# Attention in a fused transformer block: scores and maxima in turns, other work in single pieces

### Which function is being tuned?

```python
# x: (8, 512, 256); 16 heads of 16; latent 64; 16 experts, each takes 512 rows
h = _layernorm(x, axis=-1) * (1 + ca) + sa
x = x + ga * _L0_attn_ref(h, ...)
h = _layernorm(x, axis=-1) * (1 + cb) + sb
x = x + gb * _L0_ffn_ref(h, ...)

# _L0_attn_ref
logits = jnp.einsum('bthl,bsl->bhts', q_lat, latent_k) / math.sqrt(l)
logits = jnp.where(causal[None, None], logits, jnp.float32(-1e+30))
attn = jax.nn.softmax(logits, axis=-1)
ctx_lat = jnp.einsum('bhts,bsl->bhtl', attn, latent_v)
heads = jnp.einsum('bhtl,hld->bthd', ctx_lat, v_up)
out = heads.reshape(b, t, h * d) @ Wout.T

# _L0_ffn_ref
scores = jax.nn.sigmoid(h @ gate_w.T)
topk_score, topk_ids = jax.lax.top_k(scores.T, cap)
# 16 gated experts on the gathered rows, scattered back, and a shared gated layer
```

### Which lines change?

On TensorE the four score matmuls of a head and the four maxima matmuls (of the same head one unit later) are issued in turns, score blocks in the order 2, 1, 3, 0 and maxima blocks 1, 2, 0, 3; ScalarE's two exponentials and VectorE's maxima follow the new order of banks. `put_max` comes right behind heads 0 and 4, and waits for one bank of the next maxima. Behind the head come its pieces of other work, spread over the eight heads, with other banks. Heads are normalised at the unit after next, output projections and what hangs on them move to other heads, and the scores of a batch come a batch later. ScalarE writes the transposed maxima twice, the second time as float32 (NMf), and VectorE reads that instead of MB. The loops over heads of ScalarE, VectorE, GpSimd and the queue, and the first windows of the feed-forward part, are moved to match TensorE's; they are left out below. In them VectorE takes a head's maxima ahead of its other pieces, GpSimd masks a head first, and `normalise(u - 2)` stands where `normalise(u - 1)` did.

```diff
-BANK = {"v0": 0, "q0": 1, "k0": 0, "h2a": 0, "q1": 1, "k1": 0, "h2b": 1, "v1": 0, "outa": 1, "hTa": 1, "outb": 0,
-        "hTb": 0, "sc": 1, "p0": 0, "p1": 1, "h0": 1, "h1": 0, "s0": 1, "o0": 0, "o1": 1, "h2": 0, "h3": 1, "s1": 0}
+BANK = {"sc": 0, "q0": 0, "k0": 1, "q1": 1, "k1": 0, "h2a": 0, "v0": 1, "v1": 1, "h2b": 0, "hTa": 0, "hTb": 0, "outa": 1,
+        "outb": 0, "p0": 0, "p1": 1, "s2": 1, "h0": 1, "h1": 0, "s0": 1, "o0": 0, "o1": 1, "h2": 0, "h3": 1, "s1": 0}
...
-        def maxima(u, k):
+        def maxima(u, k, pair=None):
             base, n = 64 * (u % 2), n_head(u, k)
             if k % 4 == 0:
                 e.wait_ge(c_stack[2 * (u % 2) + k // 4], 96 * (u // 2 + 1))
-            for bank, blocks in ((0, (3,)), (1, (2, 0)), (2, (1,))):
-                if n:
-                    e.wait_ge(d_mx, 3 * (n - 1) + bank + 1)
-                else:
+            for j, i in enumerate((1, 2, 0, 3)):
+                if n and j != 2:
+                    e.wait_ge(d_mx, 3 * (n - 1) + (1, 2, None, 3)[j])
+                elif n == 0 and j == 0:
                     e.wait_ge(d_w, 3)
-                if bank == 2 and free["mb2"]:
+                if j == 0 and free["mb2"]:
                     e.wait_ge(*free["mb2"])
                     free["mb2"] = None
-                for i in blocks:
-                    o, w = MSPAN[i]
-                    m = e.matmul(MB[:, o:o + w], QS[base:base + 48, k, i * 128:(i + 1) * 128],
-                                 KS[base:base + 48, k, 0:w], start=True, stop=True)
-                m.then_inc(p_mx, 1)
+                o, w = MSPAN[i]
+                m = e.matmul(MB[:, o:o + w], QS[base:base + 48, k, i * 128:(i + 1) * 128],
+                             KS[base:base + 48, k, 0:w], start=True, stop=True)
+                if j != 1:
+                    m.then_inc(p_mx, 1)
+                if pair:
+                    next(pair, None)
         def put_max(u, half):
             e.wait_ge(d_nm2, 2 * u + half + 1)
-            last = n_head(u, 7) if half else n_head(u, 3)
-            if 3 * last + 3 < 3 * 8 * NU:
-                e.wait_ge(d_mx, 3 * (n_head(u + 1, 0) if half else n_head(u, 4)) + 3)
+            if u + 1 < NU or half == 0:
+                e.wait_ge(d_mx, 3 * (n_head(u + 1, 0) if half else n_head(u, 4)) + 1)
             e.transpose(MB[0:32, 1280:1408], NM2[:, half, :], ident).then_inc(p_mt, 1)
-            free["mb2"] = (d_nm, 2 * u + half + 1)
+            free["mb2"] = (a_nm, 2 * u + half + 1)
         def main(u, k):
             base, n = 64 * (u % 2), n_head(u, k)
             if k % 4 == 0:
                 e.wait_ge(c_nm[k // 4], 16 * (u + 1))
-            for bank, blocks in ((0, (0,)), (1, (1, 3)), (2, (2,))):
+            for j in (2, 1, 3, 0):
                 if n == 0:
                     e.wait_ge(a_rows, 1)
-                elif bank < 2:
-                    e.wait_ge(a_p, 2 * (n - 1) + bank + 1)
-                for j in blocks:
-                    o, w = SPAN[j]
-                    m = e.matmul(LB[:, o:o + w], KS[base:base + 50, k, j * 128:(j + 1) * 128],
-                                 QS[base:base + 50, k, 128 * j:512], start=True, stop=True)
-                if bank != 1:
+                elif j in (2, 0):
+                    e.wait_ge(a_p, 2 * (n - 1) + (2 if j == 0 else 1))
+                o, w = SPAN[j]
+                m = e.matmul(LB[:, o:o + w], KS[base:base + 50, k, j * 128:(j + 1) * 128],
+                             QS[base:base + 50, k, 128 * j:512], start=True, stop=True)
+                if j in (3, 0):
                     m.then_inc(p_mm, 1)
+                yield
...
             b, odd = u // 2, u % 2
             new, new2, old, old2 = b + 1 < NB, b + 2 < NB, 1 <= b, 2 <= b
             for k in range(8):
-                if k == 1:
+                scored = main(u, k)
+                next(scored)
+                if u + 1 < NU:
+                    maxima(u + 1, k, scored)
+                for _ in scored:
+                    pass
+                if k == 0:
                     put_max(u, 1)
-                if k == 5 and u + 1 < NU:
+                if k == 4 and u + 1 < NU:
                     put_max(u + 1, 0)
-                if not odd:
-                    if k == 1 and new:
-                        vproj(b + 1, 0, "v0")
-                    if k == 3 and new:
-                        qk(b + 1, 0, 0, "q0")
-                        qk(b + 1, 0, 1, "k0")
-                    if k == 6 and new:
-                        qk(b + 1, 1, 0, "q1")
-                    if k == 7 and new:
-                        qk(b + 1, 1, 1, "k1")
-                    if k == 5 and old2:
-                        h2T(b - 2, 0, "h2a")
-                    if k == 7 and old2:
-                        h2T(b - 2, 1, "h2b")
-                else:
-                    if k == 1 and new:
-                        vproj(b + 1, 1, "v1")
-                    if k == 2 and old:
-                        outproj(b - 1, 0, "outa")
-                    if k == 3 and new2:
-                        hT(b + 2, 0, "hTa")
-                    if k == 3 and old:
-                        outproj(b - 1, 1, "outb")
-                    if k == 4 and new2:
-                        hT(b + 2, 1, "hTb")
-                    if k == 7 and old2:
-                        scores(b - 2, "sc")
-                main(u, k)
-                if (u, k) == (0, 4):
-                    e.wait_ge(d_w, 4)
-                    e.wait_ge(d_gate, 1)
-                if u + 1 < NU:
-                    maxima(u + 1, k)
                 if k in (4, 5):
                     pv(u, 0, k - 4)
                 if k in (0, 1) and u:
                     pv(u - 1, 1, k)
+                if (u, k) == (0, 4):
+                    e.wait_ge(d_w, 4)
+                    e.wait_ge(d_gate, 1)
+                if not odd:
+                    if k in (1, 2) and new:
+                        qk(b + 1, 0, k - 1, ("q0", "k0")[k - 1])
+                    if k == 3 and b >= 3:
+                        scores(b - 3, "sc")
+                    if k in (6, 7) and new:
+                        qk(b + 1, 1, k - 6, ("q1", "k1")[k - 6])
+                else:
+                    if k == 1 and old2:
+                        h2T(b - 2, 0, "h2a")
+                    if k in (2, 3) and new:
+                        vproj(b + 1, k - 2, f"v{k - 2}")
+                    if k == 3 and old2:
+                        h2T(b - 2, 1, "h2b")
+                    if k in (5, 6) and new2:
+                        hT(b + 2, k - 5, ("hTa", "hTb")[k - 5])
+                    if k in (6, 7) and old:
+                        outproj(b - 1, k - 6, ("outa", "outb")[k - 6])
...
-            if w == 3:
+            if w == 1:
+                scores(NB - 3, "s2")
+            if w == 4:
+                outproj(NB - 1, 0, "o0")
+                outproj(NB - 1, 1, "o1")
+            if w == 5:
                 h2T(NB - 2, 0, "h0")
                 h2T(NB - 2, 1, "h1")
                 scores(NB - 2, "s0")
-            if w == 4:
-                outproj(NB - 1, 0, "o0")
-                outproj(NB - 1, 1, "o1")
...
-            e.activation(NMh[half][:], MB[0:32, 1280:1408], ACT.Copy, scale=-1.0).then_inc(a_nm, 1)
+            e.activation(NMh[half][:], MB[0:32, 1280:1408], ACT.Copy, scale=-1.0)
+            e.activation(NMf[half][:], MB[0:32, 1280:1408], ACT.Copy, scale=-1.0).then_inc(a_nm, 1)
...
             e.wait_ge(p_mm, 2 * n + 1)
             if n >= NP:
                 e.wait_ge(p_pv, (n - NP) // 4 + 1)
+            e.activation(P[n % NP][:, 512:1280], LB[:, 512:1280], ACT.Exp).then_inc(a_p, 1)
+            e.wait_ge(p_mm, 2 * n + 2)
             e.activation(P[n % NP][:, 0:512], LB[:, 0:512], ACT.Exp).then_inc(a_p, 1)
-            e.wait_ge(p_mm, 2 * n + 2)
-            e.activation(P[n % NP][:, 512:1280], LB[:, 512:1280], ACT.Exp).then_inc(a_p, 1)
...
-            for bank, blocks in ((0, (3,)), (1, (2, 0)), (2, (1,))):
-                e.wait_ge(p_mx, 3 * n + bank + 1)
+            for bank, blocks in ((2, (1,)), (1, (2, 0)), (0, (3,))):
+                e.wait_ge(p_mx, 3 * n + 3 - bank)
...
             e.scalar_tensor_tensor(out=NMx[half][:], in0=NMh[half][:].bitcast(F32), scalar=PC[0:32, 0:1],
-                                   in1=MB[0:32, 1280:1408], op0=ALU.mult, op1=ALU.subtract).then_inc(d_nm, 1)
+                                   in1=NMf[half][:], op0=ALU.mult, op1=ALU.add).then_inc(d_nm, 1)
...
```

More of the change, by code:

```diff
@@ L132, in block_program @@
     NM2 = at("NM2", 225600, [128, 2, 32])
+    NMf = [at(f"NMf{i}", 225856 + 512 * i, [32, 128]) for i in range(2)]
     NMh = [at(f"NMh{i}", 186144 + 512 * i, [32, 128], F32R) for i in range(2)]
@@ L366, in sync_program @@
                 if not odd:
-                    if b >= 2 and k == 0 and b + 2 < NB:
+                    if b >= 2 and k == 2:
+                        store_x2(b - 2)
+                    if b >= 2 and k == 5 and b + 2 < NB:
```

(174 more changed lines are left out.)

### What did one profiled run look like?

One profiled execution on the slowest core, in us unless ns is written; L12 is line 12 of the kernel. 1 busy time (PEld: TensorE's weight loads), 2 busy tenths in 40 slices (PEclk: granted clock), 3 DMA queues, 4 the chain that ended last, 5 costly groups with the idle time before them and its releaser, 6 DMA issues.

```text
span 1296.0 us, 21609 instructions
## 1 busy us (share of the span) xinstructions
PE 1167.2 (90%) x7422; PEld 912.2 (70%) x7422; DVE 867.7 (67%) x2206; ACT 595.0 (46%) x1053; POOL 641.0 (49%) x680
## 2 busy tenths in 40 slices
PE   4788988888888888999979899999999999999997
PEld 3455655555555544788767788888888888888886
DVE  5676666686766664567776677766677777766662
ACT  2245555565565556332214445544444445444442
POOL 4123354454546345622232565655655655666554
PEclk9778988898999978999988999999999999999998
DMA  5835465746665563467443545455454445565531
GB/s 159 98 50 104 68 133 85 165 95 149 132 119 122 100 142 145 165 208 197 151 152 118 119 133 143 122 148 152 119 131 135 117 139 131 138 152 121 137 96 17
DMA packets 102076, 165.46 MB, mean 128 GB/s; under 512 B 18120, under 2 KB 67784, under 8 KB 99920
## 3 DMA queue, kind: packets, MB, share of 16 engines
q1 hardware_dynamic: 86544, 137.86, 41.9%
q0 software_dynamic: 14336, 25.70, 10.3%
q10 hardware_dynamic: 1088, 0.52, 0.2%
HBM read 103.97 MB, written 34.13 MB: 107 GB/s over the span
## 4 chain that ended last, share of the span: by engine, by line
PE 39%; POOL 21%; issue 18%; DVE 10%; DMA 7%; ACT 3%; SPq 2%; ACTq 0%; POOLq 0%; DVEq 0%
POOL HTl L1636 11%; PE LB L763 6%; PE MB L763 6%; PE UB L612 5%; PE XB L504 4%; DVE junk L1168 4%; POOL out_y L1684 4%; PE LB L504 4%; PE MB L504 4%; PE UB L504 4%; POOL XG L1643 3%; PE LB L597 3%; PE MB L574 2%; DMA rdD<-D 2%; DMA XT<-hD 2%
## 5 line engine op out<-in xcount | busy, mean ns | idle before, releaser
L1636 POOL TENSOR_TENSOR HTl<-HF,HTh 128x512 fp32r<-128x512 f32 x160 | 223.0, 1399 | 250.3 <-ACT HTh L970 250.0
L1168 DVE CUSTOM_DVE_ANT_0 junk<-MB,MK 128x512 bf16<-128x512 f32 (+3 forms) x512 | 219.4, 486 | 42.9 <-PE MB L574 42.0
L1558 POOL TENSOR_SCALAR_AFFINE_SELECT P<-P 128x256 f32<-128x256 f32 x256 | 100.1, 417 | 148.2 <-ACT P L910 148.1
L597 PE MATMUL LB<-QS,KS 50*128 50x512 f32 (+3 forms) x512 | 130.8, 365 | 30.3 <-ACT P L908 21.1
L574 PE MATMUL MB<-KS,QS 48*128 48x512 f32 (+3 forms) x512 | 140.2, 380 | 8.9 <-DVE wol L1145 2.5
L970 ACT ACTIVATE HTh<-HF 128x512 fp32r<-128x512 f32 x160 | 100.4, 627 | 89.0 <-DVE HF L1436 89.0
L1684 POOL DMA_INDIRECT out_y<-EO,IDX x64 | 106.7, 1667 | 69.2 <-DVE EO L1521 63.7
L597 PEld LDWEIGHTS LB<-QS,KS 50*128 50x128 f32 x512 | 87.8, 193 | 74.1 <-issue 26.4
L977 ACT ACTIVATE SIL<-LB,gbT 128x512 f32<-128x512 f32 x64 | 43.8, 685 | 186.9 <-PE LB L504 186.9
L612 PE MATMUL UB<-P,V 128*32 128x512 f32 (+3 forms) x1024 | 104.2, 533 | 8.0 <-POOL P L1558 8.0
L763 PE MATMUL LB<-WDh,HTh 128*128 128x256 f32 x320 | 94.3, 295 | 18.4 <-POOL HTl L1636 18.4
(11 more groups left out here) (265 smaller groups left out, 2997.7 us busy)
## 6 DMA issues: line engine op xcount, KB each, us to landing
WR<-in_gw SPq DMA_DIRECT2D x16, 1024.0 KB, 7.6
WR<-in_uw SPq DMA_DIRECT2D x16, 1024.0 KB, 4.9
WR<-in_dw SPq DMA_DIRECT2D x16, 1024.0 KB, 5.5
QS<-ST SPq DMA_DIRECT2D x96, 128.0 KB, 4.3
KS<-ST SPq DMA_DIRECT2D x96, 128.0 KB, 5.3
hD<-h SPq DMA_DIRECT2D x8, 1024.0 KB, 5.3
XT<-hD SPq DMA_DIRECT2D x8, 1024.0 KB, 9.6
X<-in_x SPq DMA_DIRECT2D x8, 512.0 KB, 6.5
```

The costliest lines, as they stand in the source:

```text
L597: m = e.matmul(LB[:, o:o + w], KS[base:base + 50, k, j * 128:(j + 1) * 128], QS[base:base + 50, k, 128 * j:512], start=True, stop=True)
L1168: m = e.tensor_tensor_reduce(junk[:, o:o + w], MB[:, o:o + w], MK[:, 512 - w:512], 1.0, -3e38, ALU.add, ALU.max, NM[:, k // 4, 4 * (k % 4) ...
L1636: e.tensor_tensor(HTl[:, slot, :], HF[i][:], HTh[:, slot, :].bitcast(F32), ALU.subtract).then_inc(g_ht, 1)
```

### How long did it take before?

| | before |
|---|---|
| time, median of 3 runs | 1301.99 us |
| time of the profiled execution | 1297.74 us |
| its span | 1296.0 us |
| TensorE matmul busy | 1167.2 us (90%) |
| VectorE busy | 867.7 us (67%) |
| GpSimd busy | 641.0 us (49%) |
| ScalarE busy | 595.0 us (46%) |

### Did it help?

Faster: a run takes 4.7% less time than it did.

The change made the kernel faster: 1236.91 us (median of four runs, 1234.27 to 1243.31) against 1300.87 us before, a ratio of 0.9527 with a 95% interval of 0.9487 to 0.9567. The last product with P starts at 456.9 us instead of 518.4 us, so 61.5 us came off the attention. Behind it the kernel needs 779.4 us (1236.3 - 456.9) instead of 777.6 (1296.0 - 518.4).

A forecast was written before the change was run, and what follows sets the result against it. TensorE was taken to set the pace of the attention part (80 to 520 us); 32 + 10 - 9 - 2 = 31 us off, counted as 34 with the clock, from 1302: likeliest 1268 us, range 1240 to 1298.

The forecast's parts named there:

- Scores and maxima in turns: Attention: taking turns pairs more score and maxima matmuls; a sixth of 128 heads saves 1 us each, 21 us, half counted: 10.
- TensorE's waits: Attention: waits for exponentials, UB copy, maxima ahead of the transpose and masks, about 48 us; two thirds expected to go: 32.
- The transpose behind its head: Attention: the transpose follows straight behind its head and waits for VectorE, perhaps 0.3 us in 31 cases, 9 us more at most.
- The moved scores: Scores of one batch move behind the attention, costing about 2 us.
- The clock: Attention: TensorE's granted clock (0.91, 0.93) may rise with fewer gaps; 0.01 is worth about 4 us; total off goes from 31 to 34.
- One piece of other work behind each head: Attention: nearly every head followed by other work, one reason for 32 us less waiting; a head behind such work runs paired.

### Why the prediction missed, and where the time came from

**The main cause.** The attention ended 61.5 us earlier, and the largest part that a run shows comes from ScalarE's order: a head now finds its score banks (LB) and maxima banks (MB) free more often when TensorE reaches it. Before, ScalarE's exponentials were queued behind copies that wait for other engines: the normalised heads (39.3 us of idle time) and the projected v (12.3 us). So LB came free late. Moving just these two copies behind the next exponentials in the old kernel (and GpSimd's half of the normalised heads with them) took it from about 1301 to 1275.64 us (ratio 0.9810, interval 0.9734 to 0.9886, which is 15 to 35 us): some 25 us, two fifths of the gain, are shown to come from that. A further 21 us came when the exponentials and maxima in that kernel were cut to 64 columns, which frees LB and MB sooner. The change does not shorten them; that run shows what banks held too long cost in the old order, not which of its moves undid it. The source of the last 17 us stays open. That run still had three waits on TensorE that the new kernel has hardly or not at all: 23.0 us for VectorE's maxima, held up behind the copy of the normalised heads, which had moved by only one head and still waited 62.4 us for GpSimd (the new kernel has 2.6 and 0.4 us for the two, with that copy two or three heads later still); 13.8 us for the spare bank UB; and 11.1 us for the masks (2.3 in the new kernel). No run changed one of these three alone.

**Scores and maxima in turns (forecast: part of 10 us by more pairs).** This is the step that failed most, in its size and in the larger part of its cause. TensorE's busy time with scores and maxima fell by about 34 us (152.7 to 118.5), not 10, most of it by more overlap. The turns made only a part: put into the old kernel alone they took 10.9 us off that time, added 6.0 us of idle time and gained 0.3% (1295.22 us), and taken out of the new one they cost nothing measurable (1239.69 against 1236.91 us). The two groups overlap in either order of issue when both banks are free. With the exponentials alone made short, LB was free and MB was not, and a head right behind another ran 0.99 us of scores and then 1.32 us of maxima.

**TensorE's waits (forecast: two thirds of 48 us, less 9 for the transposes, so 23).** The five kinds of wait that the forecast added up (for the two exponentials, the copy out of UB, the maxima ahead of the transpose, the masks) were 51.5 us over the whole attention (21.1, 2.8, 11.9, 7.7 and 8.0) and are 20.5 after (5.8, 12.4 and 2.3; the others are not listed): 31.0 us less. The forecast had no term for what came in their place: the wait for the store of the maxima rose from 3.1 to 20.7 us. Idle time fell by 13.1 us in all, not 23.

**The transpose behind its head (forecast: 9 us more at most).** TensorE now transposes the maxima right behind a head and waits for VectorE there. The sign was right, the size smaller: 12.4 against 7.7 us.

**The moved scores (forecast: 2 us more behind the attention).** The gate scores of one batch moved there. Right: it takes 779.4 against 777.6 us.

**The clock (forecast: 3 us).** The granted clock in the attention rose from 0.88 to 0.90, which by the forecast's own rate (4 us for 0.01) is about 8 us, an estimate, spread over all matmuls. The matmuls outside scores and maxima were busy 14.3 us less (243.8 to 229.5), and the clock does not account for all of it: 1.6 us are gate products that moved behind the attention, and with the pieces of the new kernel joined two by two these matmuls were busy 228.8 us at a granted clock of 0.88, that of the old kernel. The forecast had no term for the rest, and its source stays open.

**One piece of other work behind each head (the reason that was given for both gains).** It did not hold. Joined two by two in the new kernel, the pieces cost nothing that can be measured (1240.71 us): 14 us more busy time with scores and maxima, 12 us less idle time, of which 9.5 are the wait for the store of the maxima (20.7 to 11.2 us). The prediction read TensorE's waits and took ScalarE for an engine with time to spare, being busy under 59 us in 100. It never asked what ScalarE waited for ahead of its exponentials; the 39.3 us for the normalised heads stood in the waits view.

**The sum.** 13.1 us of idle time, 34.2 of scores and maxima and 14.3 of other matmuls are 61.6 us, against a forecast of 34. The direction was right, the likeliest time (1268 us) was 31 us too high, and the range ended at 1240, 3 us above the measured time.

### What carries over to other kernels?

Before moving work on the busiest engine, list what the lightly loaded engine that feeds it waits for, and in which order: a copy that waits 3 us for a third engine delays every instruction behind it, and its low busy share hides that. On such an engine put first what frees the bank that the busiest engine needs next, then the copies. Where two groups of matmuls can overlap, what counted most here was that the outputs of both were free; look for heads whose groups ran one behind the other and ask for each which bank was held, and by whom.

### What did the runs show of the hardware?

Matmuls of scores and of maxima, which read different halves of the partitions, did not start in the order in which they were issued: with all four scores issued first, the first maxima started at 305.18 us, before the second score at 305.54. The Trainium skill, "TensorE: Matmul & The Clock Gate", section "The mechanism", says that matmuls keep program order in start and end and that only weight loads are pulled ahead. The starts in this trace differ from that, and the measured times, which show no difference between the two orders (1236.91 and 1239.69 us), agree with the trace.

A small transfer took long to land. The store of the maxima is 16 KB. In the kernel after, one was issued at 281.28 us, and the scores that need it started at 291.09, having waited 2.61 us; in 278 to 292 us the DMA engines were 0.94 busy. Its line, and the one that waited for it, in the timeline of the kernel after:

```profile
281.28 0.62 ACTq L906 DMA_DIRECT2D QS<-NMx  x1
...
291.09 0.58 PE L603 MATMUL LB<-QS,KS 50*128 50x256 f32 x1 [2.61 <-DMA QS<-NMx]
```

Between 200 and 300 us the DMA engines' busy share rose from 0.60 to 0.83 and what they moved from 125 to 149 GB/s. Over the attention the bytes are about the same, 52 MB before and after (113 GB/s for 459.0 us, 130 for 397.5), in a shorter time, but they kept the engines busy for longer in all: 0.55 of 459.0 us is 252 us, 0.70 of 397.5 is 278. That the store is slow because of them was not tried by itself.
